# A message stage that takes a row's sums one group sooner and splits seven bins four to three between ScalarE and VectorE

### Which function is being tuned?

```python
h = relu(layernorm(x)); x = x + segment_sum(h[src], dst, 6250)
h = relu(layernorm(x)); out = h; y = h
for l in range(3):
    ...                                   # mask per edge from y[row], y[col]
    rowsum = segment_sum(mask, row, n) + 1e-06
    d = clip(rowsum ** -0.5, 0, 10)
    vals = mask * d[row] * d[col]
    y = segment_sum(vals[:, None] * y[col], row, n)      # the message stage
    out = out + y
return x + out
```

### Which lines change?

VectorE scales three bins of each group and ScalarE four. VectorE takes the sums of the row before at group 5 of 0 to 6, ahead of that group's third part, where it took them at group 6 and behind its third part. GpSimd's subtraction is untouched.

```diff
     LATE = min(5, NG - 1)
-    LOW = min(4, G - 1)
+    TAKE_AT = min(LATE, NG - 1)
+    LOW = min(3, G - 1)
...
                         dve.tensor_tensor(message[:, g, 0:LOW, 0, :], low_ps[(b * NG + g) % 3][:, 0:LOW, :],
                                           k.mask[:, bass.ds(r * NB + g * G, LOW)].unsqueeze(2).to_broadcast([P, LOW, D]),
                                           ALU.mult).then_inc(s["low_scaled"], 1)
+                        if g == TAKE_AT and not first:
+                            take(r - 1, 1 - b)
                         late(r, g, b, 2, first, third)
-                        if g == NG - 1 and not first:
-                            take(r - 1, 1 - b)
```

### Where does the old version spend its time?

How to read it: one execution, slowest core, us unless ns; L and a number is a source line. 1 busy time by engine, 2 the same in 40 slices (tenths; PEclk the granted TensorE clock), 3 DMA queues, 4 the chain that set the end, 5 groups by cost and what they waited for, 6 DMA issues and landing times. The chain is left out here.

```text
span 4296.5 us, 257308 instructions
## 1 busy us (share of the span) xinstructions
PE 3754.2 (87%) x99727; PEld 3555.5 (83%) x99728; DVE 3612.2 (84%) x5865; ACT 1965.7 (46%) x5107; POOL 2355.7 (55%) x3286
## 2 busy tenths in 40 slices
PE   5888678888689999799988999799997999979997
PEld 4777577887569999788868999788885999978887
DVE  8999867787758888899966888799995888879998
ACT  5888767777621111555541111255552111135554
POOL 3777523333223333789962333399894333359987
PEclk8888799999889999899989999899998999989999
DMA  1000189999637776566626777566662777756665
GB/s 31 2 2 2 35 282 327 323 330 321 217 131 248 249 248 225 150 171 171 171 72 217 247 247 247 175 173 171 172 170 79 246 247 247 247 151 170 170 171 138
DMA packets 521189, 794.22 MB, mean 185 GB/s; under 512 B 61718, under 2 KB 461514, under 8 KB 521098
## 3 DMA queue, kind: packets, MB, share of 16 engines
q1 hardware_dynamic: 500714, 714.25, 52.5%
q0 software_dynamic: 20384, 78.69, 6.7%
HBM read 672.34 MB, written 120.42 MB: 185 GB/s over the span
## 5 line engine op out<-in xcount | busy, mean ns | idle before, releaser
L1547 POOL TENSOR_TENSOR message<-message 128x448 f32<-128x448 f32 x1029 | 1244.7, 1242 | 195.9 <-ACT message L1531 195.9
L1243 PE MATMUL pre_ps<-rows_a,hotT_a 128*128 128x64 bf16 x21609 | 1302.6, 194 | 55.0 <-DMA hotT_a<-hot_scratch 27.8
L1243 PE MATMUL pre_ps<-table,hotT_a 128*128 128x64 bf16 x21609 | 1301.7, 194 | 1.8 <-issue 1.8
L1243 PEld LDWEIGHTS pre_ps<-rows_a,hotT_a 128*128 128x128 fp8e4 x21609 | 1130.4, 98 | 81.4 <-issue 64.4
L1243 PEld LDWEIGHTS pre_ps<-table,hotT_a 128*128 128x128 fp8e4 x21609 | 1132.8, 98 | 0.8 <-issue 0.7
L1558 DVE TENSOR_TENSOR message<-message 128x448 f32<-128x448 f32 x1029 | 993.5, 966 | 69.3 <-POOL message L1547 69.3
L1359 DVE SCALAR_TENSOR_TENSOR weighed<-pre_ps,w 128x448 f32<-128x448 f32 x1029 | 642.3, 624 | 279.8 <-PE pre_ps L1243 192.8
L1531 ACT ACTIVATE message<-high_ps,mask 128x64 f32<-128x64 f32 x3087 | 699.7, 326 | 248.2 <-PE high_ps L1490 231.2
L1502 PE MATMUL sum_ps<-message,hot_b 128*128 128x192 bf16 x7203 | 783.9, 247 | 6.1 <-DVE message L1558 5.7
L1490 PE MATMUL low_ps<-table,hot_b 128*128 128x64 bf16 x12348 | 529.3, 193 | 152.9 <-issue 62.4
L1490 PEld LDWEIGHTS low_ps<-table,hot_b 128*128 128x128 fp8e4 x12348 | 473.1, 98 | 195.0 <-issue 181.9
(11 more groups left out here) (160 smaller groups left out, 5142.8 us busy)
## 6 DMA issues: line engine op xcount, KB each, us to landing
hotT_a<-hot_scratch SPq DMA_DIRECT2D x1029, 224.0 KB, 4.5
hot_b<-hot_scratch SPq DMA_DIRECT2D x1029, 224.0 KB, 2.7
hot_scratch<-hot SPq DMA_DIRECT2D x343, 336.0 KB, 7.8
hot_a<-hot_scratch SPq DMA_DIRECT2D x147, 784.0 KB, 5.0
places<-slots_scratch POOLq DMA_DIRECT2D x196, 224.0 KB, 6.8
places<-slots_scratch POOLq DMA_DIRECT2D x98, 336.0 KB, 7.2
out<-res SPq DMA_DIRECT2D x1, 1536.0 KB
slots_scratch<-bins SPq DMA_DIRECT2D x49, 16.0 KB, 1.4
```

Of the source, the lines that this page charges most:

```text
L1243: last = nc.tensor.matmul(pre_ps[g][:, j, :], hotT[:, b, g, end, j * P:(j + 1) * P].bitcast(FP8), table, start=end + part == 0, stop=end = ...
L1547: pool.tensor_tensor(message[:, g, :, 1, :], message[:, g, :, 0, :], top[:, g, :, 0, :, 1], ALU.subtract).then_inc(s["rest_ready"], 1)
```

### How long did it take before?

| | |
|---|---|
| median of 3 runs | 4300.82 us (4297.33 to 4306.86) |
| the profiled execution | 4298.2 us, span 4296.5 us |
| TensorE busy | 3754.2 us (87%) |
| VectorE busy | 3612.2 us (84%) |
| ScalarE busy | 1965.7 us (46%) |
| GpSimd busy | 2355.7 us (55%) |
| DMA | 794.22 MB, mean 185 GB/s |

### What was expected?

The prediction took waits at each row's end to bound the kernel, beyond its busiest engine. A row of 8.85 us, 0.53 less, over 147 rows saves 78 us: 4223 us, range 4195 to 4265.

### Did it help?

Faster: a run takes 1.5% less time than it did.

The kernel with the change takes 4236.38 us (median of 4 runs, 4234.48 to 4238.69) where the kernel before took 4299.61 us (median of 4, 4297.33 to 4306.86) on the same chip: a ratio of 0.985, 95% interval 0.9833 to 0.9867. That is 63.2 us less, or 0.43 us if spread over the 147 rows. The forecast was 78 us less (4223 us, 4195 to 4265).

The account below looks back on a forecast made before the run.

Parts of the forecast that it names:

- The cause: At each row's end ScalarE waits for VectorE's take, then GpSimd for ScalarE; up to 0.93 us a row goes.
- The fourth bin on ScalarE: In each ScalarE group: about 0.21 us more, 0.95 us against a group of 1.2 to 1.3, off the path.
- The way to a slower kernel: ScalarE still paces the row's start, 0.21 us more in 147 rows, 31 us: 4332 us; chance of slower 0.04.
- The lighter scaling on VectorE: VectorE's scaling falls from 410 ns by about 70; otherwise 1.27 us steps and take, 9.2 us a row, become the limit.
- The size: In the message stage: 8.85 us a row, 0.53 less, over 147 rows, 78 us; nothing moves elsewhere.
- GpSimd's: GpSimd's need in a row with the change: 7 times 1.23 = 8.6 us.
- some gain would be given back: VectorE's third part takes 1.02 us beside GpSimd, 0.61 where it idles; more overlap returns some gain, no total given.
- TensorE's need: TensorE's need in a row with the change: 231.04/250 of 9.4 = 8.7 us.

### Why was the prediction right, and where its accounts were off?

**The cause, right.** The prediction said that rows were held up at their end. VectorE took the row's sums out of PSUM (the take) as its last piece of work there, ScalarE stood still for it, and GpSimd then waited for ScalarE. That is the main cause of the measured gain. ScalarE's wait for the take fell from 410.4 us in 147 times to 46.5 in 72, and GpSimd's idle time before its subtractions from 195.9 us to 66.2. Taking ScalarE out of that wait by another way, with its scaling of the row's sums moved to group 3 of the following row and nothing changed on VectorE, gave the same ratio of 0.985 [0.9833, 0.9866] as the change. Moving the take ahead of one third part (VectorE's subtraction of 128x448), with the old split, gave 0.984 [0.9823, 0.9858]: one third part, 0.94 us, was enough. Two of the prediction's readings are off, and nothing hangs on them. ScalarE was busy 134.57 of 250 us, so three engines were nearly full and not four. And 2016.95 us is where ScalarE's scaling of the sums starts; it ends at 2017.30.

**The fourth bin on ScalarE, right.** It was priced at 0.21 us and 0.95 us a group, off the path. It takes 0.93 us of a 1.21 us step in mid-row. The way to a slower kernel that the prediction named, a fourth bin that holds up each row's start at 31 us in all, needs a ScalarE that still comes late. With the split alone changed it did: GpSimd's idle time grew by 30.6 us. But its subtractions shortened by 28.6, and the time stayed (ratio 1.0004 [0.9993, 1.0015]).

**The lighter scaling on VectorE, wrong.** The prediction held that without it VectorE, at seven steps of 1.27 us (one step a group) and 0.27 for the take, 9.2 us a row, would become the limit. With the take moved and the old split of four bins the kernel took 4235.0 us, as fast as with the whole change. The step that failed is the reading of 1.27 us as VectorE's work. The third part lasts 1.02 us in that step, and 0.61 where GpSimd idles, as in this line of the timeline before, at a stage's end:

```profile
2205.64 0.61 DVE L1558 TENSOR_TENSOR message<-message 128x448 f32<-128x448 f32 x1
```

So about 0.4 us of it is wait. Shorter scaling only makes the wait longer (a mean third part of 978 ns beside four bins and 1044 beside three, both with the take moved), as the take makes it shorter (0.82 in place of 1.08). 278 us more of scaling in the changed kernel cost 12 us.

**What does set the step.** One GpSimd subtraction and one VectorE third part, both with two operands in SBUF, hinder each other, and a pair takes 1.27 us as long as what VectorE does out of PSUM fits beside it. With the scaling issued twice it still fitted; only with the take on top was the step 1.33 us. With the third part halved, GpSimd's unchanged subtraction fell from 1.31 to 0.93 us and the kernel to 4171.87 us. The timelines after show how the two take turns:

```profile
2001.37 1.08 DVE L1559 TENSOR_TENSOR message<-message 128x448 f32<-128x448 f32 x1
2001.94 1.31 POOL L1548 TENSOR_TENSOR message<-message 128x448 f32<-128x448 f32 x1
2002.64 1.08 DVE L1559 TENSOR_TENSOR message<-message 128x448 f32<-128x448 f32 x1
```

GpSimd's subtraction ends 0.80 us after the third part before it (2003.25 against 2002.45), and the next third part ends 0.47 us after that (2003.72). These make up the 1.27, and each is 0.13 or 0.14 us shorter than the 0.93 and 0.61 us that the two last undisturbed. The Trainium skill, page "SBUF — State Buffer", section "Who interferes with whom", states that VectorE with two SBUF inputs contends with a GpSimd instruction that reads SBUF, and that with at most one, outside its two-port modes, it does not. By that rule the third part contends, and the scaling (PSUM and the mask) and the take (PSUM) do not. The traces agree in all three: in the changed kernel every scaling took 342 to 359 ns and every take 340 to 358, and with the third part halved GpSimd's subtraction stayed at 0.93 us (median of 1029) with both of them running beside it. The same page of the Trainium skill says, in the section "SBUF: two separate sides", that the one that starts first holds the shared ports for its whole instruction and the other is blocked. By the lengths shown, 0.93 and 0.61 us, that would make 1.54, but the measured pair takes 1.27: some 0.13 us of each overlaps with the other. The measurement decides; whether that part lies at the start or at the end of an instruction stays open.

**The size, 63 us in place of 78.** The prediction expected 8.85 us a row, 0.53 less, above needs of 8.7 us for VectorE, 7 times 1.23 = 8.6 for GpSimd and 8.7 for TensorE. GpSimd's was the term sized too small: 1.23 was its mean over a run of seven before, with a short subtraction at the row's start in it, and in mid-row it already stepped by 1.27. The row after is 8.91 us, seven times 1.27. Inside the three stages 68.5 us were gained, 0.47 us a row; the other 5 us were lost outside them in the profiled executions. That some gain would be given back as the two engines overlap more was right: 61.9 of GpSimd's 129.7 us. TensorE's need was put at 8.7 us a row by its busy time; it is 8.47 us where nothing else holds it, with the third part halved.

### What carries over to other kernels?

Before you price work that is taken off an engine, see whether that engine's other instructions are at their own length: one that is 1.02 us long in one place and 0.61 in another may hold a wait, and then work taken off the engine only lengthens that wait, as it did here. A rarely run step that makes one engine stand still for another cost only the part that reached the engine that set the pace (29.6 us of waiting on ScalarE, 0.3 on GpSimd), and the remedy may lie at either end: the supplier sooner, or the consumer later. Look for the floor of a new schedule in the undisturbed middle of the old one: the 1.27 us a group after the change stood there before it.

### What did the runs show of the hardware?

A float32 subtraction of 128x448 on GpSimd takes 0.93 us alone and 1.31 beside VectorE's subtraction of the same size; VectorE's takes 0.61 alone and up to 1.34. Both are shown as busy for all of that time, so two engines at 100% (150.00 of 150 us each) were not two engines at work: 0.27 us of VectorE work could be added to each 1.27 us step, and in six steps of seven it was free.
